# The rest of the transposed probabilities in one operation of 1024 columns instead of two of 512

### What does this kernel compute?

```python
def _edge_scores(h, a_k):
    e = jnp.einsum('bid,bjd->bij', h * a_k[:, 0], h)
    return jax.nn.leaky_relu(e, negative_slope=0.2)
e_0 = _edge_scores(h, a_0)
...
scores = jnp.where(adj == 1, e_0, NEG_INF)
...
alpha = jax.nn.softmax(scores, axis=-1)
gnn = jnp.einsum('bij,bjd->bid', alpha, h)
x = _layernorm(x + gnn, axis=-1)
```

### What does the change do?

`split_rest` makes one operation of 1024 columns where it made two of 512, and its semaphore counts one per tile instead of two. The transposes of the next tile wait once, for all of it, ahead of the first of the eight; before, they waited for the first half ahead of the first and for the second half ahead of the fifth. The gather waits for the same data as before, under the new count.

```diff
             for j in range(T):
-                if g >= 1 and j % Q == 0:
-
-                    pe.wait_ge(lo_ready, 2 * (g - 1) + j // Q + 1)
+                if g >= 1 and j == 0:
+
+                    pe.wait_ge(lo_ready, g)
                 last = pe.transpose(ps_trans[:, j, :], probs[:, g % ROW_SLOTS, j * P:(j + 1) * P], ident[:, :])
...
             dve.wait_ge(hi_ready, g + 1)
-            for k in range(2):
-                half = slice(k * BANK, (k + 1) * BANK)
-                dve.scalar_tensor_tensor(pT_lo[:, g % 2, half],
-                                         ps_trans[:, k * Q:(k + 1) * Q, :].rearrange("p t d -> p (t d)"), P_SCALE,
-                                         pT_hi[:, g % 2, half], op0=ALU.mult, op1=ALU.subtract).then_inc(lo_ready, 1)
+            dve.scalar_tensor_tensor(pT_lo[:, g % 2, :], ps_trans[:, :, :].rearrange("p t d -> p (t d)"), P_SCALE,
+                                     pT_hi[:, g % 2, :], op0=ALU.mult, op1=ALU.subtract).then_inc(lo_ready, 1)
...
             if g < G - 2:
-                pe.wait_ge(lo_ready, 2 * g + 2)
+                pe.wait_ge(lo_ready, g + 1)
```

### What did one profiled run look like?

How to read it: one execution, slowest core, us unless ns; L and a number is a source line. 1 busy time by engine, 2 the same in 40 slices (tenths; PEclk the granted TensorE clock), 3 DMA queues, 4 the chain that set the end, 5 groups by cost and what they waited for, 6 DMA issues and landing times.

```text
span 249.8 us, 6852 instructions
## 1 busy us (share of the span) xinstructions
PE 238.6 (96%) x2464; PEld 182.9 (73%) x2464; DVE 228.9 (92%) x573; ACT 232.6 (93%) x291; POOL 221.5 (89%) x205
## 2 busy tenths in 40 slices
PE   6889999999999999999999999999999999999982
PEld 2357867777877788778777877787786788778781
DVE  0669999999999999999999999999999998898896
ACT  3799989999999999999999999999999999999893
POOL 2949789989999999999999999999999999999723
PEclk9999999999999999999999999999999999999997
DMA  6999899987499956999589984999569444910104
GB/s 186 290 276 291 180 311 333 216 197 228 128 237 218 282 178 206 195 184 343 173 200 238 237 254 142 239 190 284 182 197 247 172 130 169 217 39 1 45 3 127
DMA packets 70834, 49.74 MB, mean 199 GB/s; under 512 B 46096, under 2 KB 62480, under 8 KB 70800
## 3 DMA queue, kind: packets, MB, share of 16 engines
q1 hardware_dynamic: 69984, 48.71, 74.3%
q10 hardware_dynamic: 816, 0.59, 0.8%
HBM read 41.42 MB, written 4.19 MB: 183 GB/s over the span
## 4 chain that ended last, share of the span: by engine, by line
issue 31%; POOL 26%; PE 23%; ACT 10%; DMA 5%; DVE 3%; SPq 1%; POOLq 1%; ACTq 0%
POOL mask L482 13%; POOL sloped L494 9%; PE ps_edge L513 8%; PE ps_trans L571 7%; ACT probs L558 4%; PE ps_out L642 3%; ACT pT_hi L580 3%; PE ps_out L645 3%; PE ps_out L644 3%; DMA adj_in<-in_adj 2%; DMA x_pair<-hT 2%; POOL std_inv L692 2%; ACT sloped L536 1%; ACT y_out L710 1%; DVE neg_scores L548 1%
## 5 line engine op out<-in xcount | busy, mean ns | idle before, releaser
L494 POOL TENSOR_TENSOR sloped<-sloped,mask 128x1024 f32<-128x1024 f32 x60 | 128.1, 2136 | 6.8 <-ACT sloped L536 6.6
L513 PE MATMUL ps_edge<-hT 128*128 128x512 f16 x384 | 93.3, 379 | 0.8 <-DVE row_min L548 0.7
L642 PE MATMUL ps_out<-x_pair,pT_hi 128*128 128x129 f16 x496 | 87.1, 220 | 0.4 <-DMA x_pair<-hT 0.4
L645 PE MATMUL ps_out<-x_pair,pT_lo 128*128 128x129 f16 x496 | 87.0, 220 | 0.0
L644 PE MATMUL ps_out<-x_pair,pT_hi 128*128 128x128 f16 x496 | 87.0, 219 | 0.0
L588 DVE SCALAR_TENSOR_TENSOR pT_lo<-ps_trans,pT_hi 128x512 f16<-128x512 f32 x124 | 79.5, 681 | 5.9 <-ACT pT_hi L580 2.7
L548 DVE CUSTOM_DVE_ANT_0 neg_scores<-ps_edge,sloped 128x1024 f32<-128x1024 f32 x64 | 77.6, 1214 | 3.8 <-ACT sloped L536 2.0
L558 ACT ACTIVATE probs<-neg_scores,row_min 128x1024 f32<-128x1024 f32 x64 | 73.7, 1153 | 0.4 <-DVE row_min L548 0.2
L536 ACT ACTIVATE sloped<-ps_edge 128x1024 f32<-128x1024 f32 x64 | 65.7, 1027 | 6.6 <-PE ps_edge L513 4.0
L571 PEld LDWEIGHTS ps_trans<-ident,probs 128*128 128x128 f32 x496 | 56.0, 141 | 20.1 <-ACT probs L558 12.0
L482 POOL TENSOR_SCALAR mask<-adj_in 128x1024 bf16<-128x1024 int32 x63 | 65.8, 1044 | 3.5 <-DMA adj_in<-in_adj 3.5
(11 more groups left out here) (68 smaller groups left out, 125.3 us busy)
## 6 DMA issues: line engine op xcount, KB each, us to landing
adj_in<-in_adj SPq DMA_DIRECT2D x63, 512.0 KB, 4.2
out<-y_out SPq DMA_DIRECT2D x15, 256.0 KB, 4.3
x_squares<-in_x SPq DMA_DIRECT2D x28, 128.0 KB, 5.2
x_raw<-in_x SPq DMA_DIRECT2D x7, 512.0 KB, 6.0
x_raw<-in_x ACTq DMA_DIRECT2D x1, 256.0 KB, 3.6
x_raw<-in_x SPq DMA_DIRECT2D x1, 256.0 KB, 4.8
adj_in<-in_adj ACTq DMA_DIRECT2D x1, 256.0 KB, 4.6
adj_in<-in_adj SPq DMA_DIRECT2D x1, 256.0 KB, 4.9
```

The costliest lines, as they stand in the source:

```text
L494: pool.tensor_tensor(sloped[:, g % 2, c:N], sloped[:, g % 2, c:N], mask[:, g % MASK_SLOTS, c:N], ALU.add).then_inc(masked_ready, 1)
L513: last = pe.matmul(z[:, c:c + BANK], hT[:, b % 2, kind, rows], hT[:, b % 2, m, c:c + BANK], start=start, stop=stop)
L642: pe.matmul(place[:, 0:D + 1], pT_hi[:, g % 2, pj], x_pair[:, b % 2, j, D:2 * D + 1], start=(j == 0), stop=False)
L645: last = pe.matmul(place[:, 0:D + 1], pT_lo[:, g % 2, pj], x_pair[:, b % 2, j, D:2 * D + 1], start=False, stop=(j == T - 1))
```

### How fast was the old version?

| | before |
|---|---|
| median of 3 runs | 251.75 us (251.53 to 252.79) |
| profiled execution, its own time | 251.6 us |
| profiled execution, span | 249.8 us |
| PE busy | 238.6 us (96%) |
| ACT busy | 232.6 us (93%) |
| DVE busy | 228.9 us (92%) |
| POOL busy | 221.5 us (89%) |
| rest of the probabilities (L588), 124 operations | 79.5 us |

### Did it help?

Slower: a run takes 1.4% more time than it did.

The kernel took 255.38 us (median of 6 runs, 255.02 to 256.50) where the kernel before took 251.60 us (6 runs in the same session). The ratio of the runs is put at 1.0135, with a 95% interval of 1.0101 to 1.0168; the two medians alone differ by 3.78 us, or 1.5%. It is slower, by more than the noise. The profiled execution after took 255.77 us and its span is 254.0 us against 249.8; TensorE's mean granted clock was 0.995 before and 0.999 after, which is its level of 2.4 GHz in both.

The account below looks back on a forecast made before the run. No engine had much to spare, so waits of PE, ACT and POOL counted; 2.5 to 5 us for delayed transposes, partly given back by an earlier merge, made about 2.3 us slower: 254.0 us, range 250.5 to 258.0.

Parts of the forecast that it names:

- slower as the likeliest case: Whole kernel: about 2.3 us or 0.9% slower; chances slower 0.55, within half a per cent 0.30, faster 0.15.
- DVE's saving: One DVE operation of about 1.21 us replaces two taking 1.29: 0.08 us less per tile, 62 tiles, 5 us at most.
- much of this turns into a wait: On DVE, the rest begins only when ACT's high part ends, so much of the saving becomes waiting there; no separate size.
- DVE as the common pacemaker: Counter-case: 0.08 us per tile reaches the end for over half the tiles, transposes' delay absorbed: 249.0 us; chance of faster 0.15.
- 0.1 to 0.2 us in some 25 tiles: On PE, transposes whose weight loads already idled behind the exponentials start later: 2.5 to 5 us charged.
- some gain: An earlier merge on DVE gives back some of the 2.5 to 5 us charged to the transposes; no separate size.
- The path of the delay: PE's delay passes through the next edges to the slope on ACT and to POOL's addition; no separate size.

### Why was the prediction right?

**The outcome and its cause.** 254.0 us had been forecast, in a range of 250.5 to 258.0, with slower as the likeliest case; the kernel took 255.38 us, 3.8 us more than before by the medians (a ratio of 1.0135, interval 1.0101 to 1.0168). The cause is the later release of the transposes' one PSUM buffer. With the two operations of 512 columns left as they were and only the wait moved to the end of both, the kernel was 2.4% slower than before. With the release later than before but still ahead of the exponentials' end (768 and 256 columns), it was not slower: a ratio of 0.9993.

**DVE's saving is real and worth nothing that these runs resolve.** The prediction had 1.21 us for the one operation, taken from the merge's length, and 0.08 us saved per tile. The operation measured 1.219 us, and the pair had occupied DVE for 1.29. The prediction also said that much of this turns into a wait, since the rest starts only when the high part ends. DVE's busy time in the rest fell by 3.9 us and its idle time ahead of it rose by 6.7 us, from 5.9 to 12.6. Two halves narrowed to 476 columns, which save the same without any later release, gave a ratio of 1.0002. So the prediction's strongest counter-argument, DVE as the common pacemaker, does not hold.

The Trainium skill (VectorE: DVE Perf Modes, the section on the TRN2 errata) puts the measured fixed term of a vector operation that reads SBUF at about 150 cycles of a 0.96 GHz clock, paid once per operation; worked out from these figures, an estimate of 0.156 us. The operations here read PSUM as well, and the trace comes near it: 2 x 0.681 - 1.219 = 0.143 us. But the pair's two operations overlapped, so only 1.29 - 1.22 = 0.07 us of it was to be had.

**The delay was placed rightly in kind, and its sum was mis-sized.** The prediction charged 0.1 to 0.2 us in some 25 tiles, those in which the transposes' weight loads had waited for the exponentials, less some gain: about 2.3 us in all. The measured loss is 3.8 us by the medians. In a steady tile the weights now follow the exponentials by 0.34 us instead of 0.05, more than was charged, but only about 0.07 us per tile reaches the end there; so it is partly luck that the sum came within 1.4 us of the time. The traces show another distribution. The tiles that matter are those in which the pipeline had been catching up. With one release, transposes, high part and rest form a closed circle of 3.53 us. The old kernel, with its earlier release, could pass the same stations in 3.26 us in one tile of four, right after two tiles in which ACT had also prepared x; the new one takes 3.55. That costs 0.27 to 0.28 us per four tiles. In three of the first nine tiles the rest starts 0.9 us late, and each costs about 0.37 us more (4.35, 4.39 and 4.39 against 3.98, 4.03 and 4.02); the very first step costs 0.96 us. The first nine tiles thus lose 2.0 of the 4.3 us that separate the two profiled executions from the first high part on. About 0.5 us of this is not the change's: in the profiled execution after, a load of x that DVE needs ahead of the first rest came later, before anything that the change touches had run.

That the circle sets the floor is shown by lengthening it: two halves under the late wait, 0.07 us longer, moved the shortest steps from 3.53 to about 3.59 us, and one operation that added 2 to its semaphore, and so began 0.07 us later, moved them to 3.59 to 3.60. PE's own order of work, edges, transposes and gather, took 3.44 us from gather to gather in a tile of the kernel before in which PE waited for nothing. So a shorter circle would probably not have made the tiles much shorter; this was not tried.

**The path of the delay.** The prediction let it run through PE to the next edges, the slope and POOL's addition. POOL's idle time ahead of the addition did rise, from 6.8 to 10.4 us. But the first step is more direct: ACT's high part waits for the transposes, 4.4 us of idle time ahead of it against 0.9, and everything behind it on ACT comes later.

### What carries over to other kernels?

Merging two operations saves their fixed cost on one engine, but it also merges their signals: whoever needed the first half now waits for the whole. Before merging, look at what the consumer waits for last. If the first signal comes well ahead of the other inputs, it can be later at no cost that these runs resolve (here from 0.68 to 0.95 us after the start, a ratio of 0.9993); if the merged signal comes behind them, and producer and consumer share one buffer in a circle, the delay is paid wherever the pipeline used to catch up. Average step lengths hide this; the shortest step in a repeating pattern shows the floor.

### What did the runs show of the hardware that had not been expected?

A vector operation that adds 2 to its semaphore instead of 1 started 0.10 to 0.11 us after the end of the activation that releases it, instead of 0.03 to 0.04, in all but the few tiles in which it came later for other reasons. Two kernels show it that keep the two halves in the first nine tiles and take one operation after that; they differ in the increment alone, with the counts of the waits. The one that adds 1 took 254.54 us (a ratio of 1.0111 to the kernel before), the one that adds 2 took 256.71 us (1.0177). The trace shows where the time goes: with 1, wait and increment stand in the operation itself; with 2, a semaphore instruction of 21 ns takes the wait. It starts 0.04 us after the activation's end, where the operation started otherwise, and in 50 of the 53 tiles the operation follows 0.065 to 0.066 us later.
